# A fused four-layer attention kernel: GpSimd work moved at the start of each phase, and the values' bias moved behind the attention

## The diff under test

- `heads_phase`: clearing the value tile goes in two halves. In layer 1 the first half is cleared at once and the second after the first normalising; the split of the second half of the weights goes from GpSimd to VectorE. The values leave PSUM by a ScalarE copy instead of a VectorE add; their bias is added after the attention, where the transposed result is rounded (softmax weights sum to one). In layer 1 the values of the groups after the first are projected five and four steps earlier.
- `mlp_phase`: the split of the second weight matrix waits until the second group is normalised and goes in eight pieces; the residual's bias goes in four.
- `wide_phase`: the split of the first value weights goes from GpSimd to VectorE; the first addition of the output bias is made at step 1 instead of step -4, and its load is issued earlier.

```diff
@@ heads_phase
-        when = {..., "k0": -4, "q0": -2, "v0": 2, "v1": 3,
+        when = {..., "k0": -4, "v0": -3, "q0": -2, "v1": -1,
+    opening = {"v0": 2, "v1": 3} if first else {}      # group 0 keeps the old steps
@@ gpsimd
-            def prepare():
-                pool.wait_ge(w_hi, 2)
-                pool.tensor_tensor(w[:, 1, 1], w_raw[:, 1], w[:, 0, 1].bitcast(F32), ALU.subtract).then_inc(w_lo_pool, 1)
-                pool.memset(v[:, :, :, :, :], 0.0).then_inc(v_ones, 1)
-                pool.wait_ge(v_ones, 1)
-                pool.memset(v[:, :, :, :, DH:DH + 1], 1.0).then_inc(v_ones, 1)
+            def prepare(half):
+                pool.memset(v[:, half], 0.0).then_inc(v_zero, 1)
+                pool.wait_ge(v_zero, half + 1)
+                pool.memset(v[:, half, :, :, DH:DH + 1], 1.0).then_inc(v_ones, 1)
...
+            prepare(0)
+            if not first:
+                prepare(1)
             for s in STEPS:
...
-                        if G == 0:
-                            prepare()
...
+                if first and s == NORM:
+                    pool.wait_ge(ln.s_normed, GROUP)
+                    prepare(1)
@@ scalar
+                elif kind == "v":
+                    act.wait_ge(v_sum, G * NV_USES + n + 1)
...
+                    act.activation(v[:, G % 2, n * VB:(n + 1) * VB, :, 0:DH],
+                                   ps[:, 0:VB * VC].rearrange("p (b h d) -> p b h d", b=VB, h=KV), ACT.Copy)\
+                        .then_inc(v_set, 1)
                 elif kind == "a":
-                    act.activation(attT[:, 0, n], ps[:, :], ACT.Copy).then_inc(a_hi, 1)
+                    act.activation(attT[:, 0, n], ps[:, :], ACT.Identity, bias=cols[:, C_V + n:C_V + n + 1]).then_inc(a_hi, 1)
@@ vector
-                elif kind == "v":
...
-                    dve.tensor_tensor(v[:, G % 2, n * VB:(n + 1) * VB, :, 0:DH], ..., ALU.add).then_inc(v_set, 1)
                 elif kind == "a":
-                    dve.tensor_tensor(attT[:, 1, n], ps[:, :], attT[:, 0, n].bitcast(F32), ALU.subtract)\
-                        .then_inc(a_lo, 1)
+                    dve.scalar_tensor_tensor(attT[:, 1, n], ps[:, :], cols[:, C_V + n:C_V + n + 1],
+                                             attT[:, 0, n].bitcast(F32), ALU.add, ALU.subtract).then_inc(a_lo, 1)
...
+                    if s == RSTD:
+                        split(1)
@@ mlp_phase, gpsimd
             ln.pool_rstd(pool, 0)
+            ln.pool_rstd(pool, 1)
             pool.wait_ge(w_hi, 2)
-            pool.tensor_tensor(w[:, 1, NP_:NW], w_raw[:, NP_:NW], w[:, 0, NP_:NW].bitcast(F32), ALU.subtract)\
-                .then_inc(w_lo_pool, 1)
+            pool.wait_ge(ln.s_normed, 2 * GROUP)
+            for n in range(FT):
+                at = slice(NP_ + n * D, NP_ + (n + 1) * D)
+                pool.tensor_tensor(w[:, 1, at], w_raw[:, at], w[:, 0, at].bitcast(F32), ALU.subtract)\
+                    .then_inc(w_lo_pool, 1)
@@ wide_phase
+        def biasing(s):
+            r = next_round(s, TURN)
+            return 0 if s == 1 else r if r else None
@@ sync
             load_vb(0, 0, v[:, 1, 0])
+            for layer in range(LAYERS):
+                sp.dma_start(bo[:, layer], d["l2_bo"][layer:layer + 1].to_broadcast([P, D])).then_inc(rows_in, 16)
             load_o(0)
@@ gpsimd
-                if s == NORM - H:
-                    pool.wait_ge(w_hi, 1)
-                    split(0, 2)
...
-                r = next_round(s, TURN)
+                r = biasing(s)
@@ vector
                 if s == RSTD - H:
                     split(0)
+                if s == NORM - H:
+                    split(2)
```

More of the change, by code:

```diff
@@ L614, in heads_phase @@
     C_K = C_Q + QT
-    C_G = C_K + QT * WIDE
+    C_V = C_K + QT * WIDE
+    C_G = C_V + KT
     C_B = C_G + KT
     NC = C_B + KT
-    R_V, R_O, R_G, R_B = 0, VC, VC + D, VC + 2 * D
-    NR = VC + 3 * D
+    R_O, R_G, R_B = 0, D, 2 * D
+    NR = 3 * D
     RING = 3
@@ L626, in heads_phase @@
     if first:
-        when = {"k1": 0, "q1": 1, "t0": -6, "t1": -5, "k0": -4, "q0": -2, "v0": 2, "v1": 3,
+        when = {"k1": 0, "q1": 1, "t0": -6, "t1": -5, "k0": -4, "v0": -3, "q0": -2, "v1": -1,
                 "a0": PG + 5, "a1": PG + 6, "o0": PG + 8, "o1": PG + 9}
@@ L642, in unit, with use_group @@
         return G, r // (2 * GROUP), r // 2 % GROUP, r % 2
+    opening = {"v0": 2, "v1": 3} if first else {}
+    def use_group(t, name):
+        G = group_at(t, opening.get(name, when[name]))
+        if G == 0 or name not in opening:
+            return G
+        G = group_at(t, when[name])
+        return G if G else None
     def group_at(t, at):
@@ L654, in uses_at @@
     def uses_at(t):
-        return [(name[0], int(name[1]), group_at(t, when[name])) for name in when if group_at(t, when[name]) is not None]
+        return [(name[0], int(name[1]), use_group(t, name)) for name in when if use_group(t, name) is not None]
     uses = [use for t in STEPS for use in uses_at(t)]
@@ L693, in heads_phase @@
         psW = [t.bank(f"psW{i}") for i in range(2)]
-        (cols_in, rows_in, w_hi, w_lo, w_lo_pool, mask_set, q_sum, k_sum, v_sum, q_set, k_set, v_set, v_ones, scored, masked, peaked, eased, turned, expd, pved, o_out, o_turned, r_done,
+        (cols_in, rows_in, w_hi, w_lo, w_lo_pool, mask_set, q_sum, k_sum, v_sum, q_set, k_set, v_set, v_zero, v_ones, scored, masked, peaked, eased, turned, expd, pved, o_out, o_turned, r_done,
          normed, a_turned, a_hi, a_lo, outp, x_biased, added, gate) = [
             t.sem(n) for n in ("cols_in rows_in w_hi w_lo w_lo_pool mask_set q_sum k_sum v_sum q_set "
-                               "k_set v_set v_ones scored masked peaked eased turned expd pved o_out "
+                               "k_set v_set v_zero v_ones scored masked peaked eased turned expd pved o_out "
                                "o_turned r_done normed a_turned a_hi a_lo outp x_biased added gate").split()]
@@ L747, in _ @@
             if ahead:
-                for sem in (w_lo, w_lo_pool):
-                    sp.wait_ge(sem, 1)
+                sp.wait_ge(w_lo, 2)
                 stage.load(sp, ahead)
@@ L778, in _ @@
                 pool.memset(y_power[:, :], -0.5).then_inc(power_set, 1)
-                prepare()
+                pool.wait_ge(w_hi, 2)
+                pool.tensor_tensor(w[:, 1, 1], w_raw[:, 1], w[:, 0, 1].bitcast(F32), ALU.subtract).then_inc(w_lo_pool, 1)
+            prepare(0)
+            if not first:
+                prepare(1)
             for s in STEPS:
@@ L850, in use @@
                                            scale=cols[:, C_PICK + i:C_PICK + i + 1]).then_inc(k_set, 1)
+                elif kind == "v":
+                    act.wait_ge(v_sum, G * NV_USES + n + 1)
+                    if n == 0 and G < 2:
+                        act.wait_ge(v_ones, G + 1)
+                    if G >= 2:
+                        act.wait_ge(pved, (G - 1) * NQD)
+                    act.activation(v[:, G % 2, n * VB:(n + 1) * VB, :, 0:DH],
+                                   ps[:, 0:VB * VC].rearrange("p (b h d) -> p b h d", b=VB, h=KV), ACT.Copy)\
+                        .then_inc(v_set, 1)
                 elif kind == "a":
@@ L932, in norm, with split @@
                 dve.tensor_tensor(dst, src[:, :, :, 0:DH], den.to_broadcast(shape), ALU.mult).then_inc(normed, 1)
+            def split(k):
+                dve.wait_ge(w_hi, k + 1)
+                dve.tensor_tensor(w[:, 1, k], w_raw[:, k], w[:, 0, k].bitcast(F32), ALU.subtract).then_inc(w_lo, 1)
             def open_mask(G):
@@ L940, in _ @@
                 if s == (RSTD if first else STEPS[0]):
-                    dve.wait_ge(w_hi, 1)
-                    dve.tensor_tensor(w[:, 1, 0], w_raw[:, 0], w[:, 0, 0].bitcast(F32), ALU.subtract).then_inc(w_lo, 1)
+                    split(0)
                 if 0 <= s < UNITS:
@@ L1068, in _ @@
                 if s == when["t1"] + 1:
-                    pe.wait_ge(w_lo, 1)
-                    pe.wait_ge(w_lo_pool, 1)
+                    pe.wait_ge(w_lo, 2 if first else 1)
+                    if not first:
+                        pe.wait_ge(w_lo_pool, 1)
                 if 0 <= s < UNITS:
@@ L1161, in _ @@
             if ahead:
-                for sem in (w_lo, w_lo_pool):
-                    sp.wait_ge(sem, 1)
+                sp.wait_ge(w_lo, 1)
+                sp.wait_ge(w_lo_pool, FT)
                 stage.load(sp, ahead)
@@ L1169, in _ @@
             ln.pool_rstd(pool, 0)
+            ln.pool_rstd(pool, 1)
             pool.wait_ge(w_hi, 2)
-            pool.tensor_tensor(w[:, 1, NP_:NW], w_raw[:, NP_:NW], w[:, 0, NP_:NW].bitcast(F32), ALU.subtract)\
-                .then_inc(w_lo_pool, 1)
+            pool.wait_ge(ln.s_normed, 2 * GROUP)
[3 more added lines that the diff above has]
+                    .then_inc(w_lo_pool, 1)
             pool.wait_ge(cols_in, 32)
             for g in range(NG):
-                if g + 1 < NG:
```

(34 more changed lines are left out.)

## What the kernel has to compute

```python
# layer 1 (16 heads of 16), layer 3 (32 query heads, 8 key/value heads of 8, post-norm)
h = layer_norm(x)                       # layer 3 takes x itself
q, k, v = h @ Wq + bq, ctx @ Wk + bk, ctx @ Wv + bv
x = x + softmax(scale * q @ k.T + mask) @ v @ Wo + bo
# a gated-free MLP follows layer 1, and another follows layer 2 (256 -> 1024 -> 256)
x = x + gelu(layer_norm(x) @ W1 + b1) @ W2 + b2
# layer 2: two cross-attentions of 16 heads of 128, each with one extra learned key and value
h = layer_norm(x)
x = x + softmax(q @ [k, bias_k].T / sqrt(128)) @ [v, bias_v] @ Wo + bo
# layer 0 (before) is an attention over the feature axis; the change does not touch it
```

## Baseline

| | |
|---|---|
| median of 3 runs | 2061.91 us (2060.14 to 2066.97) |
| profiled execution | 2063.59 us, span 2061.8 us |
| TensorE (PE) busy | 1904.1 us, 92% |
| ScalarE (ACT) busy | 1150.1 us, 56% |
| VectorE (DVE) busy | 1127.3 us, 55% |
| GpSimd (POOL) busy | 789.1 us, 38% |

### One profiled run, no edit

How to read it: one execution, slowest core, us unless ns; L and a number is a source line. 1 busy time by engine, 2 the same in 40 slices (tenths; PEclk the granted TensorE clock), 3 DMA queues, 4 the chain that set the end, 5 groups by cost and what they waited for, 6 DMA issues and landing times. The chain is left out here.

```text
span 2061.8 us, 35978 instructions
## 1 busy us (share of the span) xinstructions
PE 1904.1 (92%) x13584; PEld 1537.5 (75%) x13584; DVE 1127.3 (55%) x1972; ACT 1150.1 (56%) x2461; POOL 789.1 (38%) x611
## 2 busy tenths in 40 slices
PE   7999986997988999999999999999999979899995
PEld 5666654775777888888888888888888858755553
DVE  6999977876643333333334333333333365278876
ACT  6888873443316566565665656656566543154442
POOL 1000004544115454444445445454444221155664
PEclk9999998998998999999999999999999989899998
DMA  2000003001014222212222122221220100100000
GB/s 99 21 25 24 25 12 117 23 1 65 1 38 154 72 82 73 72 52 99 76 92 84 62 93 73 76 79 52 93 82 11 41 20 1 60 27 21 17 11 21
DMA packets 34808, 110.51 MB, mean 54 GB/s; under 512 B 3536, under 2 KB 12752, under 8 KB 30032
## 3 DMA queue, kind: packets, MB, share of 16 engines
q1 hardware_dynamic: 34640, 108.21, 15.2%
HBM read 101.91 MB, written 6.29 MB: 52 GB/s over the span
## 5 line engine op out<-in xcount | busy, mean ns | idle before, releaser
L1467 POOL TENSOR_TENSOR l_w<-stage,l_w 128x1024 fp32r<-128x1024 f32 x94 | 224.2, 2385 | 269.6 <-ACT l_w L1508 269.6
L1534 ACT ACTIVATE l_probs<-l_psS,l_peak 128x129 f32<-128x129 f32 x512 | 181.8, 368 | 186.2 <-DVE l_peak L1608 185.7
L798 POOL TENSOR_TENSOR l_s_sb<-l_s_sb,l_peak 128x1024 f32<-128x1024 f32 x96 | 182.9, 1906 | 179.9 <-DVE l_peak L959 179.9
L40 PE MATMUL l_psW<-l_hT,l_w 128*128 128x512 f32 x864 | 239.5, 413 | 5.8 <-POOL l_w L770 2.8
L40 PE MATMUL l_psW<-l_w,l_cT 128*128 128x512 f32 (+2 forms) x960 | 238.5, 388 | 0.6 <-DVE l_v L900 0.5
L40 PE MATMUL l_psW<-l_cT,l_w 128*128 128x512 f32 x864 | 227.5, 399 | 0.3 <-ACT l_ln_full L561 0.3
L1484 POOL TENSOR_TENSOR l_probs<-l_probs,l_rden 128x512 f32<-128x512 f32 x128 | 133.9, 1046 | 229.5 <-DVE l_rden L1611 229.2
L40 PE MATMUL l_psW<-l_w,l_attT 128*128 128x256 f32 x1728 | 214.9, 283 | 3.5 <-DVE l_attT L906 3.3
L40 PEld LDWEIGHTS l_psW<-l_w,l_attT 128*128 128x128 f32 x1728 | 211.7, 191 | 7.3 <-DVE l_attT L906 3.7
L40 PEld LDWEIGHTS l_psW<-l_cT,l_w 128*128 128x128 f32 x864 | 162.9, 190 | 39.3 <-issue 1.0
L1638 DVE TENSOR_TENSOR l_v<-l_psW,l_vb 128x512 f32<-128x512 f32 x128 | 88.5, 691 | 178.6 <-PE l_psW L40 178.5
(11 more groups left out here) (160 smaller groups left out, 3601.9 us busy)
## 6 DMA issues: line engine op xcount, KB each, us to landing
stage<-in_l_qkv SPq DMA_DIRECT2D x32, 1536.0 KB, 6.2
l_cT<-ctxT SPq DMA_DIRECT2D x16, 1024.0 KB, 6.7
l_raw_o<-in_l_o SPq DMA_DIRECT2D x32, 512.0 KB, 3.6
ctxT<-l_cT SPq DMA_DIRECT2D x16, 256.0 KB, 2.0
stage<-in_m_w SPq DMA_DIRECT2D x4, 1024.0 KB, 7.2
l_c_raw<-in_ctx SPq DMA_DIRECT2D x16, 128.0 KB, 2.2
l_vb<-in_l_vrows SPq DMA_DIRECT2D x8, 256.0 KB, 6.4
X<-in_x SPq DMA_DIRECT2D x1, 1792.0 KB, 9.6
```

Source lines behind the costliest of these rows:

```text
L40: ins = pe.matmul(out, lhs(a), rhs(b), start=first and n == 0, stop=last and n == len(terms) - 1)
L798: pool.tensor_tensor(s_sb[:, s % RING], s_sb[:, s % RING], peak[:, s % RING].rearrange("p (n a) -> p n a", a=1) .to_broadcast([P, UNIT, P] ...
L1467: pool.tensor_tensor(w[:, p, 1, at], src, w[:, p, 0, at].bitcast(F32), ALU.subtract).then_inc(w_lo, 1)
L1534: ins = act.activation(probs[:, s % 2, b], psS[:, b, 0:KEYS], ACT.Exp, bias=peak[:, s % 2, b:b + 1], accum_out=den[:, s % 2, b:b + 1])
```

## A guess before measuring

TensorE is busy 92% of the span, so time can only be won where it stands still. Gains of 5 + 6 + 9 + 3 = 23 us, less 1 us for waits moving to transfers, give 2040 us, range 2030 to 2050.

## Timing with the edit

Change in run time: -0.75%.

The changed kernel takes 2051.0 us (median of 7 runs, 2041.59 to 2056.71); the kernel before, timed beside it, 2064.24 us (7 runs, 2060.14 to 2066.97). The ratio is 0.9925 with a 95% interval of 0.9908 to 0.9943, which is 15.5 us less (0.0075 x 2064.24).

The account below looks back on a forecast made before the run.

Parts of the forecast that it names:

- Layer 1's opening: Start of layer 1: with GpSimd empty during VectorE's normalising, the first transposes come 5 to 5.5 us earlier.
- The MLP: Second group in m1 and m2: moving GpSimd's work behind the normalising wins 3 us in each.
- the second group's wait of 2.89 us: In the MLP, TensorE's wait for normalising beside GpSimd's bias addition; counted as 3 us won in m1 and in m2.
- Layer 2's opening: Start of layer 2: bias at step 1 nearly ends the 8.11 us wait, normalising gains about 1.5; 9 us together.
- Layer 1's rounds: Masked scores in layer 1's rounds: taking the value additions off VectorE gives back perhaps 3 us.
- The 17.9 us: Time for most of which VectorE's masked scores were said to hold TensorE in layer 1's rounds.
- eight uses of two banks in eight steps: Rival, later groups' projections: 1 us each in three rounds, half the openings' gain lost, about 2076 us; slower: chance 0.02.
- Layer 3: Layer 3 keeps its opening and gains next to nothing.

## Review

### Why the prediction was right in sign and too hopeful in size

The forecast was 2040 us (2030 to 2050), about 22 us less than the 2061.91 us measured before it. Measured were 2051.0 us beside 2064.24, which is 15.5 us less (ratio 0.9925, 0.9908 to 0.9943). Reckoned from 2061.91 us, that ratio gives 2046.4 us: inside the range, on its slow side. **The main causes of the gain are layer 1 and the opening of layer 2**, which the traces give as 8.2 and 8.9 us. In layer 2, GpSimd no longer waits for the bias row ahead of the splits and the key column: that edit alone brought 6.8 us (ratio 0.9967) and cut the first scores' wait from 8.11 to 1.42 us. In layer 1, projecting the values of later groups earlier, alone, brought 8.7 us (ratio 0.9958), and the opening with GpSimd kept quiet, alone, 7.6 us (ratio 0.9963), of which its trace places 4.3 us. These three add up to 23.1 us, more than the whole; about 3 us of the difference are what the new MLP code costs by the traces, and the rest lies within the intervals of these ratios.

- **Layer 1's opening, forecast 5 to 5.5 us: right, a little less.** The transposes' wait fell from 10.91 to 6.30 us and the first scores came 4.5 us earlier after the phase's start. VectorE's normalising takes 1.38 us for four instructions without GpSimd beside it and took 6.92 with it.
- **The MLP, forecast 3 us in each of two phases: wrong.** The step that failed was to count the second group's wait of 2.89 us as gone for good, and as large in m2, where it was 2.06 us. The wait did go; GpSimd's postponed split then lay beside VectorE's casts (0.96 us instead of 0.42) and low part (2.34 instead of 1.29), and TensorE waited 4.24 us for that low part instead of 1.79. m1 and m2 together took 235.3 us after and 234.3 before; with the old MLP code in six other kernels they took 231.0 to 233.0, so a forecast gain of 6 us became a loss of about 3. The changed kernel with the old MLP phase put back took 2046.56 us beside 2065.71 (ratio 0.9901, 0.9871 to 0.993), not slower. With the split held back still further the 4.24 us fell to 1.79, a wait of 3.54 us for the third group arose, and the time stayed (ratio 0.9932). Each of the three places tried for this work on GpSimd has a price. Whether cutting the split in eight adds to it was not tried apart from the place.
- **Layer 2's opening, forecast 9 us: right**, 9.0 us at the first scores and 8.9 us over the phase.
- **Layer 1's rounds, forecast about 3 us by taking the additions off VectorE: the place was right, that mechanism is the smaller part, and the size was too small.** The 17.9 us that the forecast gave to these rounds are those of layers 1 and 3 together; layer 1 has 9.2 of them. With ScalarE emptying the values in the old order, the time gained nothing that can be measured (2063.07 us beside 2066.40, ratio 0.9989, 0.9969 to 1.001), though the trace shows the phase's last scores 2.2 us earlier. The new order alone brought 8.7 us: TensorE's wait for the masked scores in layer 1 fell from 9.2 to 4.7 us because the value projections now fill it. The forecast had named that order only as the way in which the time could get worse, eight uses of two banks in eight steps; no wait for one of these banks shows in layer 1 of the changed kernel.
- **Layer 3, forecast next to nothing: its gain is indeed nothing, but its scatter was missing from the sum.** In the profiled execution it took 289.2 us instead of 282.0. Of the 7.2 us, 5.9 lie in three stretches in which TensorE's granted clock was low (0.51 in the longest), and the last output projection took 5.46 us at clock 0.50 instead of 4.36 at 0.67. The new code of that layer is not needed for it: with the old code it took from 281.5 to 287.6 us in seven profiles of kernels that differ elsewhere. Whether the new code makes such stretches more frequent stays open (285.1, 287.7 and 289.2 us in three profiles), and so does how much the typical execution pays; undoing layer 3's part gave 2046.09 us beside 2065.71 (ratio 0.9908, 0.989 to 0.9926), which overlaps the whole change's ratio.

That the sum came as near as it did is in part luck: what the MLP lacked was partly made up by an order of projections that the forecast had counted as a risk.

By the Trainium skill's page "SBUF — State Buffer", section "Who interferes with whom", VectorE and GpSimd share a pair of ports as an exclusive lock; VectorE takes it in its two-port modes, which casts and `tensor_scalar` can enter, and a two-input VectorE operation out of SBUF also contends with GpSimd's reads. The traces agree: 6.92 against 1.38 us for the normalising, 1.11 against 0.69 us for the subtraction, and it works both ways (GpSimd's root took 1.89 us beside VectorE's split, 1.03 us without it).

### What to carry to other kernels

Before counting a wait as won, ask where the work that caused it goes and which of its neighbours waits next: of two engines that slow each other, moving one's work moves the collision. Put work that needs neither of them into the gap instead: in layer 1, projections of 1.69 us a round, moved into a wait, brought 8.7 us, where taking additions off the engine waited for brought nothing clear of noise. And an in-order engine that waits for a late transfer holds all that stands behind it, so what only later steps need belongs behind what the next step needs.

### What the hardware showed that was not expected

- Cutting GpSimd's split in eight did not make it kinder to its neighbour. One piece of 2048 columns had taken 4.61 us, and the one VectorE cast that met it took 2.16 us, ending 0.28 us after the piece. Eight pieces of 256 columns took 7.97 us in their new place, and VectorE's instructions beside them took 0.96 and 1.11 us, one after the other, where they take 0.42 and 0.69 alone.
- Stretches of low clock recur at the same places: in layer 3, four profiles of different kernels have one about 77 us after the phase's start and another at about 200 us. In that layer, except in the opening and at the phase's end, all that were seen began in the step behind a group's value projections, with TensorE busy 5.85 of 6 us before one of them. One such stretch costs 1.6 to 4.7 us, so two kernels with equal steps can differ by several us in one phase. The runs of one kernel scatter with the mean granted clock too: the fastest of the changed kernel, 2041.59 us, had 0.976, the slowest, 2056.71 us, 0.964.
